# A hybrid block of scan, linear attention and routed experts: the second round in one attention sequence and three expert groups

## The diff under test

In the second round layer B's 32 batches run as one sequence without loops. The scale chains of the norms, the gates (now row-wise logits of four tiles, a "quad", with ScalarE doing the norm in one operation) and the pieces of two routes are placed at fixed batches of it. The experts' tiles are grouped as 32, 16 and 16 with 40, 24 and 24 steps; the third group's gates and route are placed within the first group's steps, in which the residual scaling starts at step 8. The first round keeps its two groups; its loops call the same functions, GpSimd's order of gathers and adds for half 1 is changed, and the table of rows gets a third bank.

```diff
-    B_STEPS = HT * P // S
+    B_STEPS = TILES * P // S
+    for rnd, t0, tiles, bank in ((0, 0, HT, 0), (0, HT, HT, 1), (1, 0, HT, 0), (1, HT, PT, 1), (1, HT + PT, PT, 2)):
+        steps = -(-((2 * tiles * P + E * (SLOTS - 1)) // SLOTS) // E_UNROLL) * E_UNROLL
+    NORM_CHAINS = ((0, 16), (16, 12), (28, 4), (32, 8), (40, 8), (48, 8), (56, 8))
+    ROUTE_2, ROUTE_3 = 21, 29
+        def quad_at(n):
+            if 12 <= n < 20:
+                return n - 12
+            if 24 <= n < 28:
+                return n - 16
+            return 12 if n == 31 else None
...
 # GpSimd
-            for rnd in range(2):
-                for h in range(HALVES):
-                    scatter(rnd * HALVES + h, h)
-                for h in range(HALVES):
-                    gather(rnd * HALVES + h, h)
-                    if rnd == 0:
-                        for q in range(1 - h, PARTS):
-                            add_rows(h, q)
+            scatter(0)
+            scatter(1)
+            wait_stored(0)
+            gather(0, 0, HT)
+            add_rows(0, 1)
+            wait_stored(1)
+            gather(1, 0, PT)
+            add_rows(1, 0)
+            gather(1, PT, HT)
+            add_rows(1, 1)
+            scatter(2)
+            scatter(3)
+            scatter(4)
+            wait_stored(2)
+            for q in (3, 4):
+                pool.wait_ge(scattered[q], 16 * 2 * GROUPS[q].tiles)
+            gather(2, 0, GROUPS[2].tiles)
+            wait_stored(3)
+            gather(3, 0, GROUPS[3].tiles)
+            wait_stored(4)
+            gather(4, 0, GROUPS[4].tiles)
...
 # TensorE
+            def turn_quad(u, bank):
+                pe.wait_ge(f_normed, u + 1)
+                wait(pe, f_turned_copied, u)
+                for j in range(QUAD):
+                    q, i = group_of(QUAD * u + j)
+                    last = nc.tensor.transpose(ps[:, bank, j * P:(j + 1) * P], row_of(q, i), ident[:, :])
+                last.then_inc(f_turned, 1)
+            def logit_quad(u, bank, col):
+                pe.wait_ge(f_turned_copied, u + 1)
+                wait(pe, f_logits_copied, u)
+                for j in range(QUAD):
+                    last = nc.tensor.matmul(ps[:, bank, col + j * E:col + (j + 1) * E], gx[:, j * P:(j + 1) * P],
+                                            gT[:, 0:E], start=True, stop=True)
+                last.then_inc(f_logits_psum, 1)
...
                     weigh(n, b, 1)
+                    if quad_at(n) is not None:
+                        turn_quad(quad_at(n), 1)
                     if more:
                         states(n + 1, 1 - b)
+                    if quad_at(n - 1) is not None:
+                        logit_quad(quad_at(n - 1), 2, 416)
...
 # ScalarE
+            def norm_quad(u):
+                act.wait_ge(scaled_f, HALVES + chain_of(u) + 1)
+                for j in range(QUAD):
+                    t = QUAD * u + j
+                    q, i = group_of(t)
...
+                    last = nc.scalar.activation(row_of(q, i), x[:, t, :], ACT.Identity, bias=n_bias[:, t:t + 1],
+                                                scale=n_scale[:, t:t + 1])
+                last.then_inc(f_normed, 1)
...
 # VectorE, within layer B's steps
                 def step(n, b):
-                    more = not isinstance(n, int) or n + 1 < B_STEPS
+                    more = n + 1 < B_STEPS
                     mask(n, 0)
-                    if not is_at(n, 0):
+                    if n:
                         add(n - 1)
+                    after_add(n)
                     if more:
                         features(n + 1, 1 - b)
+                    after_features(n)
                     mask(n, 1)
                     if more:
                         key_sums(n + 1, 1 - b)
                         query_sums(n + 1, 1 - b)
-                    if not is_at(n, 0):
+                    if n:
                         batch_stats(n - 1)
+                    after_stats(n)
                     divide(n, b)
                     if more:
                         reciprocals(n + 1)
+                    if quad_at(n - 1) is not None:
+                        copy_logits(quad_at(n - 1), 2, 416)
+                    if more:
                         states(n + 1, 1 - b)
...
+                def after_stats(n):
+                    if n in (1, 2):
+                        added_stats(2 * n + 3)
+                    if n == 3:
+                        b_roots(1)
...
+                    if n == ROUTE_2:
+                        route_second(2)
+                    if n == ROUTE_2 + 1:
+                        route_counts(2, 1)
+                    if n == ROUTE_2 + 2:
+                        route_ranks(2)
+                        slots_of(2, 0)
...
+            experts(0)
+            experts(1)
+            layer_b()
+            for q in range(2, len(GROUPS)):
+                experts(q)
+            for c in range(GROUPS[3].tiles // QUAD):
+                combine(3, c)
+            for c in range(GROUPS[4].tiles // QUAD):
+                combine(4, c)
```

More of the change, by code:

```diff
@@ L13 @@
+from collections import namedtuple
 from contextlib import ExitStack
@@ L37 @@
 BIG = 3.0e38
+Group = namedtuple("Group", "rnd t0 tiles bank steps n0 tiles_done")
 def straight(lo, hi, unroll, body):
@@ L86, in build_hybrid @@
     W_AHEAD = 2
-    E_STEPS = -(-((2 * HT * P + E * (SLOTS - 1)) // SLOTS) // E_UNROLL) * E_UNROLL
-    ROWS = E_STEPS * SLOTS
+    GROUPS = []
+    n_steps = n_tiles = 0
+    for rnd, t0, tiles, bank in ((0, 0, HT, 0), (0, HT, HT, 1), (1, 0, HT, 0), (1, HT, PT, 1), (1, HT + PT, PT, 2)):
+        steps = -(-((2 * tiles * P + E * (SLOTS - 1)) // SLOTS) // E_UNROLL) * E_UNROLL
+        n_tiles += tiles
+        GROUPS.append(Group(rnd, t0, tiles, bank, steps, n_steps, n_tiles))
+        n_steps += steps
+    BANKS = 3
+    MAX_STEPS = max(g.steps for g in GROUPS)
+    BANK_ROWS = [SLOTS * max(g.steps for g in GROUPS if g.bank == bank) for bank in range(BANKS)]
+    QUADS = TILES // QUAD
+    NORM_CHAINS = ((0, 16), (16, 12), (28, 4), (32, 8), (40, 8), (48, 8), (56, 8))
+    ROUTE_2, ROUTE_3 = 21, 29
     SUB = SLOTS // P
@@ L339, in _ @@
             sp.wait_ge(zero_tile, 1)
-            for h in range(HALVES):
[L341 to L352, removed]
+            for bank in range(BANKS):
+                for c in range(0, BANK_ROWS[bank], ZERO_TILES * P):
+                    sp.dma_start(tok_rows[bank][c:c + ZERO_TILES * P, :].rearrange("(p t) d -> p t d", t=ZERO_TILES),
+                                 got[:, 0, 0:ZERO_TILES, :]).then_inc(zeroed[bank], 16)
@@ new lines, in load, with wait_scattered, experts @@
+            def load(q, m, k):
+                wait(sp, e_turned, GROUPS[q].n0 + m - (E_UNROLL - 1))
+                sp.dma_start(ts[:, k, :, :], tok_rows[GROUPS[q].bank][bass.ds(m * SLOTS, SLOTS), :].rearrange(
+                    "(p s) d -> p s d", s=SUB)).then_inc(e_loaded[k], 16)
+            def wait_scattered(q):
+                sp.wait_ge(scattered[q], 16 * 2 * GROUPS[q].tiles)
+            def experts(q):
+                g = GROUPS[q]
+                more = q + 1 < len(GROUPS) and GROUPS[q + 1].rnd == g.rnd
@@ L362, in step @@
                 def step(m, k):
[L363 to L369, removed]
+                    if not isinstance(m, int) or m + AHEAD < g.steps:
+                        load(q, m + AHEAD, (k + AHEAD) % E_UNROLL)
+                    elif more:
+                        if m + AHEAD == g.steps:
+                            wait_scattered(q + 1)
+                        load(q + 1, m + AHEAD - g.steps, (k + AHEAD) % E_UNROLL)
@@ L370, in step @@
                     store(m, k)
-                if h == 0:
-                    wait_scattered(0)
+                if q == 0 or GROUPS[q - 1].rnd != g.rnd:
+                    wait_scattered(q)
                     for m in range(AHEAD):
[L374 to L378, removed]
+                        load(q, m, m)
+                run_steps(sp, g.steps, E_UNROLL, step)
@@ L464, in gather @@
-            def gather(call, h):
-                for k in range(E_UNROLL):
[L466 to L474, removed]
+                    pool.wait_ge(r_slotted, 2 * q + k + 1)
@@ new lines, in scatter, with wait_stored, gather @@
+                    for i in range(g.tiles):
+                        t = g.t0 + i
+                        pool.indirect_dma_start(tok_rows[g.bank], bass.IndirectOffsetOnAxis(ap=slot[:, k, t:t + 1], axis=0),
+                                                row_of(q, i), None).then_inc(scattered[q], 16)
+            def wait_stored(q):
+                g = GROUPS[q]
+                for k in range(E_UNROLL):
+                    pool.wait_ge(e_stored[k], 16 * (g.n0 + g.steps) // E_UNROLL)
+            def gather(q, lo, hi):
+                g = GROUPS[q]
+                for i in range(lo, hi):
+                    t = g.t0 + i
+                    if t % 8 == 0:
```

(135 more changed lines are left out.)

644 lines of the change are left out of this document (393 added, 251 removed).

## The computation

```python
x = x + attn_a(layernorm(x))   # gated scan: y_t = a_t*y_(t-1) + kv_t, out = q*y
x = x + ffn(layernorm(x))      # 8 experts, the best 2 of each token, gelu, hidden width 256
x = x + attn_b(layernorm(x))   # layer B: linear attention, 16 heads of width 8, features elu+1, causal
x = x + ffn(layernorm(x))      # the same experts
# ffn: t = rmsnorm(x) * w;  top-2 of t @ gate.T;  softmax of the two scores;
#      x + sum over the two chosen experts of p_e * (gelu(t @ W1_e.T + b1_e) @ W2_e.T + b2_e)
```

## The kernel as it stood

| | |
|---|---|
| median of three runs | 1014.27 us |
| profiled execution | 1013.15 us |
| its span | 1011.4 us |
| mean granted clock of TensorE | 0.882 of 2.4 GHz |
| busy: PE, DVE, ACT, POOL | 75%, 55%, 54%, 57% |
| expert steps, whole kernel | 160 |
| indirect scatters, gathers | 256 (251.6 us), 256 (247.0 us) |

### Profiler output for the unedited kernel

One profiled execution on the slowest core, in us unless ns is written; L12 is line 12 of the kernel. 1 busy time (PEld: TensorE's weight loads), 2 busy tenths in 40 slices (PEclk: granted clock), 3 DMA queues, 4 the chain that ended last, 5 costly groups with the idle time before them and its releaser, 6 DMA issues. The chain is left out here.

```text
span 1011.4 us, 22792 instructions
## 1 busy us (share of the span) xinstructions
PE 757.0 (75%) x6445; PEld 573.8 (57%) x6446; DVE 554.6 (55%) x1542; ACT 543.5 (54%) x1336; POOL 581.1 (57%) x617
## 2 busy tenths in 40 slices
PE   0955855799998779898977999998589979882000
PEld 0533433699897656565644665665379969772000
DVE  6695694333335547767774777666553323444132
ACT  0325533577676467675746767775467747651000
POOL 5401777777477797779500007772057747775774
PEclk9977875899999989999997999999789989996555
DMA  9910111466465412110000001111036636555222
GB/s 265 380 59 6 52 52 50 152 186 186 150 184 162 129 40 54 52 50 3 0 2 1 2 2 48 52 49 56 1 100 181 182 122 182 167 157 154 73 73 76
DMA packets 77435, 98.41 MB, mean 97 GB/s; under 512 B 14104, under 2 KB 65200, under 8 KB 76080
## 3 DMA queue, kind: packets, MB, share of 16 engines
q1 hardware_dynamic: 57952, 60.84, 19.3%
q0 software_dynamic: 16384, 33.59, 11.5%
q10 hardware_dynamic: 3024, 3.09, 1.0%
HBM read 45.04 MB, written 52.43 MB: 96 GB/s over the span
## 5 line engine op out<-in xcount | busy, mean ns | idle before, releaser
L461 POOL DMA_INDIRECT tok_rows<-t_rows,slot x256 | 251.6, 983 | 293.6 <-DVE slot L1317 216.8
L472 POOL DMA_INDIRECT got<-exp_rows,slot x256 | 247.0, 965 | 104.6 <-issue 76.8
L947 ACT ACTIVATE hT<-ps,w1s 128x256 f32<-128x256 f32 x320 | 134.4, 471 | 106.4 <-PE ps L634 105.8
L634 PE MATMUL ps<-tT,w1s 128*128 128x256 f32 x640 | 172.1, 393 | 21.6 <-issue 21.2
L646 PEld LDWEIGHTS ps<-w2T,hT 128*128 128x128 f32 x1280 | 169.2, 193 | 10.0 <-issue 1.6
L646 PE MATMUL ps<-w2T,hT 128*128 x1280 | 170.4, 276 | 0.5
L1345 DVE TENSOR_TENSOR o_sb<-ps,b_all 128x256 f32<-128x256 f32 x160 | 67.9, 424 | 144.2 <-PE ps L646 136.6
L634 PEld LDWEIGHTS ps<-tT,w1s 128*128 128x128 f32 x640 | 112.7, 197 | 34.5 <-issue 24.3
L1021 ACT ACTIVATE t_rows<-ps 128x1024 f32<-128x1024 f32 x64 | 65.6, 1026 | 57.0 <-PE ps L735 57.0
L1422 DVE TENSOR_TENSOR t_rows<-ps,causal 128x1024 f32<-128x1024 f32 x64 | 78.1, 1220 | 28.2 <-PE ps L730 27.7
L1337 DVE COPY w1s<-w1T 128x258 f32 x160 | 52.5, 328 | 68.4 <-issue 62.9
(11 more groups left out here) (177 smaller groups left out, 1126.5 us busy)
## 6 DMA issues: line engine op xcount, KB each, us to landing
ts<-tok_rows SPq DMA_DIRECT2D x160, 128.0 KB
exp_rows<-o_sb SPq DMA_DIRECT2D x160, 128.0 KB
tok_rows<-got SPq DMA_DIRECT2D x10, 1024.0 KB, 11.4
tok_rows<-t_rows,slot POOLq DMA_INDIRECT x256, 2.2
got<-exp_rows,slot POOLq DMA_INDIRECT x256
out_x<-x SPq DMA_DIRECT2D x8, 512.0 KB, 3.3
got<-in_L_ffn_w ACTq DMA_DIRECT2D x1, 1024.0 KB, 13.1
b_all<-in_L_ffn_b ACTq DMA_DIRECT2D x1, 512.0 KB, 5.9
```

Of the source, the lines that this page charges most:

```text
L461: pool.indirect_dma_start(tok_rows[h], bass.IndirectOffsetOnAxis(ap=slot[:, k, h, t:t + 1], axis=0), t_rows[:, h, t, :], None).then_inc(sc ...
L472: pool.indirect_dma_start(got[:, k, t, :], None, exp_rows[h], bass.IndirectOffsetOnAxis(ap=slot[:, k, h, t:t + 1], axis=0)).then_inc(gathe ...
L634: last = nc.tensor.matmul(ps[:, 2 + b, c * SLOTS:(c + 1) * SLOTS], w1s[:, j, c * P:(c + 1) * P], tT[:, b, :], start=True, stop=True)
L947: last = nc.scalar.activation(hT[:, b, c, :], ps[:, 2 + b, c * SLOTS:(c + 1) * SLOTS], ACT.Gelu, bias=w1s[:, j, HID + c:HID + c + 1])
```

## On the chip

The edit saved 1.3% of the run time.

The change made the kernel faster by 1.3%: 1001.18 us median of four runs (998.89 to 1004.63) against 1013.96 us (1013.41 to 1016.05), a ratio of 0.987 with a 95% interval of 0.983 to 0.991. The forecast was 951 us with a range of 931 to 975, so the direction was right and the size was not: 13 us came where 63 were expected. The profiled execution has a span of 997.2 us against 1011.4.

A forecast was written before the change was run, and what follows sets the result against it. Bounds: TensorE in layer B, then GpSimd's indirect transfers at the end. Experts' start 690 + first group 85 + gathers 161 + tail 12 = 948 us of span, about 951 us measured; range 931 to 975, 8 times in 10.

The forecast's parts named there:

- The tail: End of the experts: only 128 gathers remain on GpSimd after the first group's steps, 161 us, then 12 us.
- Start of the experts: Second round, after layer B: the experts begin near 690 us, both breaks removed and their work placed inside the steps.
- The start-up: Start of layer B's sequence: said to be included in the about 330 us from 352 us to the experts.
- 32 x 2.0: Layer B: work from the breaks, placed inside the steps, adds an estimated 1.5 to 2.5 us per batch.
- 57 us gained at this point: Second round: TensorE reaches the experts near 690 us instead of near 747, some 57 us earlier.
- The undisturbed batch: Layer B: one batch without added work takes 60/7 = 8.6 us, so 32 take 274 us.
- First group: Experts' first 32 tiles: 40 steps in 79 us, 4 us to land and a little more, 85 us in the sum.
- a little: First group's steps: the small, unquantified allowance for the pieces of the third route.
- Eight more steps are hidden: Experts: groups of 32, 16 and 16 tiles need 8 more steps, 16 us, hidden from the time.
- The last group was to end at 864 us: Experts' third group: ends at 690+174 = 864 us, long before its gathers would start.
- Slower outcome at 13 us a batch: Layer B: pieces add to every batch's chain; experts start at 770, time 1031 us; chance of slower 0.03.

The follow-up runs named there:

- the kernel with all pieces left out: Kernel after without first and third routes, three quarters of quads' turns and logit matmuls, and Newton refinements from layer B on; second route kept: 959.44 us, ratio 0.948.
- the run with a quarter of each quad: Kernel after, each quad turning only one of its four tiles and computing logits with one matmul instead of four: 989.65 us, ratio 0.978 to the kernel before.
- all eight kernels: The kernel before (1013.96 us), the kernel after (1001.18 us) and six edits of the kernel after (952.93 to 993.67 us).
- all seven kernels with the change: The kernel after (1001.18 us) and the six edits of it (952.93 to 993.67 us).

## Looking back

### Why the prediction was wrong in size

**Main cause of the measured outcome.** The change removes a break, and puts most of what stood in it as pieces (scale chains, gates, two routes) inside layer B's steps, and the gates and route of the third expert group inside the first group's steps. There it is paid again. Layer B took 335.6 us for its 32 batches, against 325.4 before with the break inside it (39.0 us between two divisions). So the first scatter of token rows, which comes after 24 of these batches, was at 633.5 us instead of 607.5, and the experts began at 719.4 us instead of 734.0. From there the first group took 106.3 us up to the first gather, and 128 gathers and the tail took 171.5 us, without a gap. GpSimd's stretch of 256 transfers is 40.2 us shorter than before, above all because the 51 us in which it waited for the second half's route are gone, but it starts 26.0 us later: 14.2 us of span. That these pieces keep the gain small is shown by leaving them out. With two of the three routes, three quarters of the matmuls of the quads (router logits of four tiles) and the Newton refinements of the scale chains left out, the same order took 959.4 us, some 40 us less (42 by the medians, 39.5 against the kernel before timed beside it); layer B took 303.4 us and the first scatter was at 606.5.

**The tail: right.** The forecast said that after the first group's steps only 128 gathers and about 12 us remain on GpSimd. They took 160.6 us without a gap (825.72 to 986.36) and 10.8 us.

**Start of the experts, forecast 690, measured 719.4: the largest miss.** Three things were wrong in this step.
- The start-up was said to be in the sum and was not. 690 is 352 + 338, and 338 is 274 + 32 x 2.0: batches and pieces alone (the text says 330, which would give 682). In the kernel after, the first round's experts hold TensorE until 362 us, when layer B's first matmuls start, and its first division is at 381.0: 29 us after 352. That is the size of the miss.
- Both ends of the old kernel's stretch were misread from a table with steps of 25 us. In its trace layer B starts at 360.5 us, not 352, and the experts at 734.0, not 747. So the forecast of 57 us gained at this point was one of 44 us to begin with, and 14.6 us came.
- The undisturbed batch was taken as 60/7 = 8.6 us by counting seven divisions in a window of 60 us. Two neighbouring starts show 9.0 to 9.2. This cost nothing in the end, by luck: 31 intervals of 9.08 us are 281.5 us instead of 274, the pieces added (335.6/31) - 9.08 = 1.75 us a batch or 54 us instead of 64, and the two together are 335.6 us against the forecast's 338. Another 2.8 us pass from the last division to the first expert.

The forecast also saw only layer B's end as the start of the experts. The 64 scatters after the first route are a second limit of the same height: the first turn came 86 us after the first scatter. With both routes left out of layer B that layer was 11.4 us shorter, and TensorE then waited 6.1 us for the scattered rows before its first expert.

**First group, forecast 85 us from its start to the first gather, measured 106.3.** The forecast gave 79 us to 40 steps and "a little" to the third route, that of the last expert group. The first-to-40th bias addition took 93.9 us, against 77.9 before the change. With the third route alone left out it took 83.5 us, and the first gather came 97.2 us after the first turn. The route's small linked operations sit ahead of VectorE's bias additions, and its count sits in TensorE's order, where it waited 4.8 us for the picks; the step with it was 5.6 us longer. With three quarters of the quads' matmuls left out and the route in place the group took 91.0 us; with both and the refinements left out it took 80.7 us. What the last 2.8 us are is open. The forecast also had no term for filling the pipeline: from the first turn to the first bias addition 9.1 us pass (9.7 us before the change). TensorE had waited 1.6 us for the rows ahead of it, and its granted clock was 0.61 from 720 to 725 us and 0.70 from 725 to 730.

**"Eight more steps are hidden": right, but by luck.** The last group was to end at 864 us, some 30 us before its gathers would start. Its last bias addition was at 941.5 us, 5.7 us before the first of them, and about 2 us of that went to its store. 88 steps took 222 us from the first turn instead of 174, since steps with pieces or with additions of gathered rows last longer than 2.0 us.

**Slower outcome at 13 us a batch: did not happen.** The pieces did fill part of the idle time; a batch took 10.8 us.

The two misses, 29 and 21 us, less 1.5 us of the tail, are the 49 us between the forecast span of 948 us and the measured 997.2.

### What to carry to other kernels

When work is moved from a break into the steps of a pipeline, it is removed from the path only as far as the engine that takes it is idle at that place in its order. Read the period from neighbouring starts, not from a count in a window, and read where a stage starts and ends from its first and last instruction, not from a table of stretches: in the trace of the kernel before, layer B's first division at 379.5 us and the first expert at 734.0 would have shown 27 us of start-up and 13 us that were not there to gain. Add the pieces per step and not as an average.

Where one queue carries the tail, account for that queue: its first issue, its gaps and its last issue. Afterwards this gives the change of the span to 0.1 us. As a forecast it would have asked the question that was missed: at what time are the first slots ready?

### What the runs showed of the hardware

VectorE's small operations stretched while GpSimd multiplied and added in SBUF. VectorE in the kernel after, in the batch of 15.1 us:

```profile
412.15 2.29 DVE L1249 TENSOR_TENSOR sv<-sv 128x16 f32<-128x16 f32 x1
414.47 0.18 DVE L1250 SCALAR_TENSOR_TENSOR sv<-sv 128x16 f32<-128x16 f32 x1
414.68 1.13 DVE L1251 SCALAR_TENSOR_TENSOR sv<-sv 128x16 f32<-128x16 f32 x1
```

and GpSimd at the same time:

```profile
412.36 2.04 POOL L555 TENSOR_TENSOR got<-got,prob 128x512 f32<-128x512 f32 x2
414.48 1.31 POOL L558 TENSOR_TENSOR got<-got 128x512 f32<-128x512 f32 x1
```

An operation of 0.17 us on 16 columns took 2.29 and 1.13 us, and each ended within 0.04 us of the end of a GpSimd instruction (414.44 and 414.40; 415.81 and 415.79); the mask with an operand in PSUM kept its 1.22 us. What is hit depends on what falls there. With the chain's refinements left out a scan of layer B (normally 0.68 us) took 2.67 us in the same place, and the pair of batches took 24.3 us instead of 24.4:

```profile
413.14 2.67 DVE L1660 TENSOR_TENSOR_SCAN zc<-one_row,qk 128x256 f32<-128x256 f32 x1
```

In the kernel with all pieces left out, whose instructions at this place are the same, layer B ran 1.7 us later and GpSimd's part began 1.8 us earlier. The scan started between two of GpSimd's instructions and kept its 0.68 us:

```profile
414.88 0.68 DVE L1679 TENSOR_TENSOR_SCAN zc<-one_row,qk 128x256 f32<-128x256 f32 x1
```

There the pair took 19.0 us. And in the run with a quarter of each quad, where the chain is untouched, the same six refinements came before GpSimd's first addition (413.42 us) and took 0.17 or 0.18 us each:

```profile
410.52 0.17 DVE L1247 TENSOR_TENSOR sv<-sv 128x16 f32<-128x16 f32 x1
410.72 0.17 DVE L1248 SCALAR_TENSOR_TENSOR sv<-sv 128x16 f32<-128x16 f32 x1
```

So a shift of some 3 us between the two engines is worth up to 5 us in this pair. Part of that is TensorE's clock. Its longest wait for VectorE here was 3.7 us in the kernel after, 1.7 without the refinements, 1.6 with a quarter of each quad and 0.6 with all pieces out, and its granted clock from 420 to 424 us was then 0.50, 0.50, 1.00 and 1.00. The Trainium skill, "GPSIMD Engine Reference", section "Specifications", says that GpSimd's SBUF interfaces are shared with VectorE and that contention arises with VectorE instructions in a 2-port mode or with two SBUF inputs. The rows above agree, as the stretched operations in them read two SBUF inputs; in another place of this stretch of work one with a single tensor input took 1.13 us too. In the batch of 17.6 us seven operations of a chain took 7.1 us together, where the like take 0.2 to 0.4 us each in a quiet place, and TensorE waited 4.1 and 3.1 us for VectorE's results. No run here takes GpSimd's additions away, so how much of the two long batches is theirs stays open.

The issue of indirect transfers hardly reacted to anything that ran beside it: the first group's 64 scatters took 81.0 to 81.8 us from the first start to the last in all eight kernels, 128 gathers 160.5 to 161.0 us in all seven kernels with the change.

TensorE's granted clock can differ between two executions of the same instructions. Behind a batch in which it had waited 1.8 and 2.5 us for VectorE, the next batch ran at 1.00 and took 10.4 us in the kernel after, and ran at 0.86 and took 12.0 us in the kernel without the third route.
